# Scores by two row groups of TensorE with the mask written by TensorE, and the first norm divided over three engines

### What does this kernel compute?

```python
# layer 1: x (32 sequences, 64 tokens, 128 = 16 heads of 8)
qkv = src.reshape(B, S, H, 8).transpose(0, 2, 1, 3)
attn = sliding_attn(qkv, qkv, qkv, w=32)          # softmax(q k + band mask) v, no projections
x = layernorm(src + attn, ln1_g, ln1_b)           # "the first norm"
ff = max(x @ W1 + b1, 0) @ W2 + b2
out = layernorm(x + ff, ln2_g, ln2_b)             # then x = layernorm(x + out)
# layer 2: q from x, k and v from ctx, each with a projection; window of 16 keys; output projection
# last layer: 7 of 64 tokens of each sequence are selected; rmsnorm, rope, attention, mlp, scattered back
```

### What was edited?

The features are laid out by two row groups of 64 rows, each with 32 features of each of the two sequences. The head mask has 4 columns for 8, the spread on GpSimd gives 512 columns for 1024, and the scores of a tile are four matmuls of 64 rows and 256 columns for two of 128 rows and 512 columns; each row group writes a bank of its own. TensorE writes the mask of every tile with two bfloat16 matmuls; ScalarE's mask writes and their semaphore are gone. What fills the features (`build_quad`, `project`, `queries_out`) works on 32 rows at a time, so it has twice as many instructions. In the first norm GpSimd adds the residual, VectorE keeps the statistics and computes the shift, ScalarE scales, and GpSimd multiplies by the weight and adds the bias a quad at a time, after its own last spread. ScalarE turns the first quad out only after it has scaled all tiles; TensorE computes the keys and values of the first quad ahead of the first feed-forward matmul, and the transposes of the first quad leave the end of the attention.

```diff
@@ -58,7 +59,7 @@
     npad = np.where(pos < W - 1, np.minimum(pos + 1, W - 1 - pos), 0)
     c["npad"] = npad[:, None]
     c["pad_ceiling"] = np.where(npad > 0, 0.0, -NEG)[:, None]
-    c["head_of_row"] = ((p % 64)[:, None] // HD == np.arange(8)[None])
+    c["head_of_row"] = ((p % 32)[:, None] // HD == np.arange(HG)[None])
     c["earlier_row"] = p[:, None] < p[None, :]
     c["ones"] = np.ones((P, P))
     c["fold"] = pos[:, None] == k[None]
...
@@ -323,6 +324,15 @@
         block = ctx.enter_context(nc.Block())
+        RG_B = ((0, 0), (0, 1), (1, 0), (1, 1))
+
+        def rows_of(rg, b):
+            at = 64 * rg + 32 * b
+            return slice(at, at + 32)
+
+        def own_q(rg, b, t, n):
+            return q_diag[rows_of(rg, b), t:t + n, :, 64 * b:64 * b + 64]
+
         def head_view(ap):
             return ap.rearrange("p (h k) -> p h k", k=S)
...
@@ -333,13 +343,13 @@
         def att_spread(pool, s, n, before=None, after=None, mult=nc.gpsimd.tensor_tensor, first=0):
-            hm = con_at("head_of_row")[:, None, :, None].to_broadcast([P, 2, 8, S])
+            hm = con_at("head_of_row")[:, None, :, None].to_broadcast([P, 2, HG, S])
             for i in range(first, n):
                 if before:
                     before(i)
                 if i >= 2:
                     pool.wait_ge(s["scores"], i - 1)
-                mult(k_heads[:, i % 2], k_comp[:, i, :, None, :].to_broadcast([P, 2, 8, S]),
+                mult(k_heads[:, i % 2], k_comp[:, i, :, None, :].to_broadcast([P, 2, HG, S]),
                                         hm, ALU.mult).then_inc(s["spread"], 1)
                 if after:
                     after(i)
...
@@ -349,26 +359,28 @@
             def put_mask(bk):
-                nc.tensor.matmul(bank[:, bk, :], mask_lhs, mask_of(bk // 2), start=True, stop=False)
+                nc.tensor.matmul(bank[:, bk, :], mask_lhs, mask_of(bk // 2), start=True, stop=True)
             def scores(i):
                 if have_q:
                     have_q(i)
-                if i < 2 and seed:
-                    put_mask(2 * i)
-                    put_mask(2 * i + 1)
+                if seed:
+                    if i >= 2:
+                        pe.wait_ge(s["shifted"], i - 1)
+                    put_mask(2 * (i % 2))
+                    put_mask(2 * (i % 2) + 1)
                 elif i == 0:
                     put_mask(1)
                     put_mask(2)
-                elif not seed:
+                else:
                     put_mask(3)
                 pe.wait_ge(s["spread"], i + 1)
-                if i >= 2:
-                    pe.wait_ge(s["seeded"], i - 1)
                 for g in (0, 1):
-                    last = nc.tensor.matmul(bank[:, 2 * (i % 2) + g, :], q_diag[:, i, g],
-                                            k_heads[:, i % 2, g].rearrange("p h k -> p (h k)"),
-                                            start=False, stop=True, skip_group_check=i >= 2)
+                    for rg in (0, 1):
+                        r = slice(64 * rg, 64 * rg + 64)
+                        last = nc.tensor.matmul(bank[:, 2 * (i % 2) + rg, g * 256:(g + 1) * 256], q_diag[r, i, g],
+                                                k_heads[r, i % 2, g].rearrange("p h k -> p (h k)"),
+                                                start=False, stop=True, skip_group_check=True)
                 last.then_inc(s["scores"], 1)
             def turn(i):
...
@@ -408,12 +420,7 @@
                 if i >= 2:
                     weigh(i - 2)
-        def att_act(act, s, n, pad, mask, beside=None):
-            def put_mask(i):
-                act.wait_ge(s["shifted"], i - 1)
-                nc.scalar.copy(bank[:, 2 * (i % 2):2 * (i % 2) + 2, :].rearrange("p a (h k) -> p (a h) k", k=S),
-                               mask[:, None, :].to_broadcast([P, H, S])).then_inc(s["seeded"], 1)
-
+        def att_act(act, s, n, pad, beside=None, also=None):
             def evac(i):
                 act.wait_ge(s["transposed"], i + 1)
                 if i >= 2:
...
@@ -430,11 +437,14 @@
                     nc.scalar.activation(pad_exp[:, i % 4], neg_max0[:, i % 4], ACT.Exp).then_inc(s["pad"], 1)
                 act.wait_ge(s["shifted"], i + 1)
                 nc.scalar.activation(probs[:, i % 2], probs[:, i % 2], ACT.Exp).then_inc(s["exp"], 1)
-                if i + 2 < n:
-                    put_mask(i + 2)
+                if also:
+                    also(i)
             if beside:
                 beside()
             evac(n - 1)
+            if also:
+                for i in range(n, n + 12):
+                    also(i)
         def att_dve(dve, s, n, pad, link, also=None, beside=None):
...
@@ -615,13 +625,23 @@
                     pool.wait_ge(s_k_in[i // 4], 16)
             def norm1(i):
+                t = i - 4
+                if t == 0:
+                    pool.wait_ge(s_x, 16)
+                if 0 <= t < NT:
+                    pool.wait_ge(att["self"]["taken"], t + 1)
+                    tt(work[:, t], work[:, t], x_tok[:, t], ALU.add).then_inc(s_norm1["summed"], 1)
                 if i % 4 == 3 and 0 <= (i - 11) // 4 < NQ:
                     rstd_of(pool, ln["ln1"], (i - 11) // 4, link)
                 if i == 14:
                     pool.wait_ge(s_w, 16 * N_W)
-                q = (i - 16) // 4
-                if i % 4 == 0 and 0 <= q < NQ:
+                q = (i - 18) // 4
+                if i % 4 == 2 and 0 <= q < NQ:
+                    side = x_side[:, 4 * q:4 * q + 4]
+                    pool.wait_ge(s_norm1["scaled"], 4 * q + 4)
+                    link(tt(side, side, rows[:, 0:1].to_broadcast([P, 4, D]), ALU.mult))
+                    tt(side, side, rows[:, 1:2].to_broadcast([P, 4, D]), ALU.add).then_inc(ln["ln1"]["y"], 4)
                     pool.wait_ge(ln["ln1"]["y"], 4 * q + 4)
                     tt(with_b2[:, 4 * q:4 * q + 4], x_side[:, 4 * q:4 * q + 4], rows[:, 4:5].to_broadcast([P, 4, D]),
                        ALU.add).then_inc(s_side, 1)
...
@@ -735,14 +755,8 @@
             pe.wait_ge(s_con, 16)
             pe.wait_ge(s_setup, 3)
             mb = lambda j: (lambda i: mask_bf[:, j, None, :].to_broadcast([P, 8, S]))
-            def turn_first(k):
-                if k == 0:
-                    pe.wait_ge(att["self"]["shifted"], NT - 1)
-                    ln_pe(pe, ln["ln1"], 0, x_side, 1)
-
             att_pe(pe, att["self"], NT, ident_bf[:, :], mb(0), True,
-                   lambda i: pe.wait_ge(s_built, 2 * (i // 4) + 1), lambda i: pe.wait_ge(s_built, 2 * (i // 4) + 2),
-                   turn_first)
+                   lambda i: pe.wait_ge(s_built, 2 * (i // 4) + 1), lambda i: pe.wait_ge(s_built, 2 * (i // 4) + 2))
             pe.wait_ge(att["self"]["taken"], NT)
...
@@ -750,8 +764,9 @@
             def project(w, src, bk, q):
                 sv = src[:, q * 512:(q + 1) * 512].rearrange("p (t b s) -> p t b s", b=2, s=S)
                 for g in (0, 1):
-                    for b in (0, 1):
-                        last = mm(bank[b * 64:(b + 1) * 64, bk, g * 256:(g + 1) * 256], w[:, g * 64:(g + 1) * 64],
+                    for rg, b in RG_B:
+                        at = rg * 64 + g * 32
+                        last = mm(bank[rows_of(rg, b), bk, g * 256:(g + 1) * 256], w[:, at:at + 32],
                                   sv[:, :, b, :], start=True, stop=True)
                 return last
...
@@ -768,6 +783,8 @@
                 last.then_inc(s_kv, 1)
             pe.wait_ge(s_w, 16 * N_W)
+            keys_values(0)
+            ln_pe(pe, ln["ln1"], 0, x_side)
             for q in range(NQ):
                 pe.wait_ge(ln["ln1"]["yT_out"], q + 1)
                 for f in range(FC):
...
@@ -777,7 +794,8 @@
                         .then_inc(s_h, 1)
                 if q + 1 < NQ:
                     ln_pe(pe, ln["ln1"], q + 1, x_side)
-                keys_values(q)
+                if q >= 1:
+                    keys_values(q)
                 pe.wait_ge(s_hT, FC * q + FC)
                 if q >= 1:
                     pe.wait_ge(ln["ln2"]["stats"], 4 * q)
...
@@ -1082,10 +1100,17 @@
             link = Chain(act, s_act)
             A, cp = nc.scalar.activation, nc.scalar.copy
-            att_act(act, att["self"], NT, False, con_at("band"), lambda: ln_act(act, ln["ln1"], 0, 1))
+            def norm1(i):
+                t = i - 12
+                if 0 <= t < NT:
+                    act.wait_ge(s_norm1["shift"], t // 4 + 1)
+                    A(x_side[:, t], work[:, t], ACT.Identity, bias=var_e[:, t:t + 1], scale=rstd[:, t:t + 1])\
+                        .then_inc(s_norm1["scaled"], 1)
+            att_act(act, att["self"], NT, False, also=norm1)
             act.wait_ge(s_w, 16 * N_W)
             act.wait_ge(s_moe["zeroed"], 16)
+            ln_act(act, ln["ln1"], 0)
             def keys_out(q):
                 act.wait_ge(s_kv, q + 1)
...
@@ -1108,10 +1133,10 @@
             def queries_out(q):
```

(72 more changed lines are left out.)

### What did one profiled run look like?

How to read it: one execution, slowest core, us unless ns; L and a number is a source line. 1 busy time by engine, 2 the same in 40 slices (tenths; PEclk the granted TensorE clock), 3 DMA queues, 4 the chain that set the end, 5 groups by cost and what they waited for, 6 DMA issues and landing times.

```text
span 531.1 us, 7617 instructions
## 1 busy us (share of the span) xinstructions
PE 379.1 (71%) x2833; PEld 269.9 (51%) x2833; DVE 321.1 (60%) x950; ACT 208.7 (39%) x324; POOL 214.7 (40%) x213
## 2 busy tenths in 40 slices
PE   1798797899687899976129938982465557896782
PEld 0455465677435565665115635751344446893552
DVE  6688787867866888775930000011788788755415
ACT  0556555334454677632024323320555323023322
POOL 7444342624355444120566556753352201620003
PEclk9999899799987999996558988987587755679788
DMA  7992000000000000002001111112300000000002
GB/s 271 414 378 67 1 1 2 2 2 1 1 1 0 1 2 2 2 21 59 1 30 51 35 46 40 51 44 82 102 2 0 0 2 0 1 1 0 1 0 80
DMA packets 17716, 23.85 MB, mean 45 GB/s; under 512 B 2320, under 2 KB 13712, under 8 KB 17040
## 3 DMA queue, kind: packets, MB, share of 16 engines
q1 hardware_dynamic: 15632, 19.17, 10.3%
q0 software_dynamic: 2048, 4.20, 2.6%
HBM read 17.07 MB, written 6.29 MB: 44 GB/s over the span
## 4 chain that ended last, share of the span: by engine, by line
PE 47%; DVE 27%; ACT 8%; issue 6%; POOL 6%; another core or an unknown queue 2%; DMA 2%; SPq 0%; DVEq 0%; POOLq 0%; ACTq 0%
PE bank L369 8%; PE bank L878 6%; PE bank L885 5%; PE bank L392 5%; PE bank L379 4%; DVE probs L475 4%; ACT probs L432 3%; DVE neg_max L446 2%; PE bank L776 2%; PE bank L786 2%; POOL rstd L520 2%; PE bank L535 2%; POOL probs L659 2%; DVE x_tok L497 1%
## 5 line engine op out<-in xcount | busy, mean ns | idle before, releaser
L342 POOL TENSOR_TENSOR k_heads<-k_comp,con 128x1024 f32<-128x1024 f32 x32 | 61.0, 1908 | 73.5 <-PE bank L369 73.4
L369 PE MATMUL bank<-k_heads,q_diag 128*128 128x512 f32 x136 | 72.8, 661 | 0.4 <-DVE k_heads L342 0.4
L446 DVE TENSOR_REDUCE neg_max<-bank 128x16 f32<-128x1024 f32 x34 | 41.6, 1223 | 34.6 <-PE bank L369 34.5
L519 POOL TENSOR_SCALAR var_e<-mv 128x4 f32<-128x4 f32 x32 | 8.5, 267 | 125.8 <-DVE mv L1500 56.0
L379 PEld LDWEIGHTS bank<-con,probs 128*128 128x128 f32 x272 | 31.5, 147 | 49.7 <-ACT probs L432 45.5
L432 ACT ACTIVATE probs<-probs 128x1024 f32<-128x1024 f32 x34 | 35.9, 1057 | 52.7 <-DVE probs L475 52.6
L379 PE MATMUL bank<-con,probs 128*128 128x128 f32 x272 | 38.5, 287 | 25.2 <-ACT probs L432 25.2
L1480 DVE TENSOR_TENSOR probsT<-bank,mb 128x512 f32<-128x512 f32 x7 | 4.8, 692 | 75.4 <-remote 42.8
L535 PE MATMUL bank<-con,x_tok 128*128 128x128 f32 x80 | 20.8, 358 | 37.6 <-DVE x_tok L497 21.9
L421 ACT COPY probsT<-bank 128x1024 f32<-128x1024 f32 x34 | 34.4, 1013 | 24.0 <-PE bank L379 24.0
L878 PE MATMUL bank<-probs,mw 128*128 128x512 f32 x64 | 33.7, 676 | 12.8 <-ACT probs L1154 9.6
(11 more groups left out here) (271 smaller groups left out, 750.5 us busy)
## 6 DMA issues: line engine op xcount, KB each, us to landing
mw<-in_mw SPq DMA_DIRECT2D x2, 2048.0 KB, 14.7
choice_rows<-hT SPq DMA_DIRECT2D x1, 2048.0 KB, 13.5
con<-in_const SPq DMA_DIRECT2D x1, 1328.5 KB, 11.1
k_comp<-in_k_self SPq DMA_DIRECT2D x4, 256.0 KB, 5.7
hT<-in_v_self SPq DMA_DIRECT2D x4, 256.0 KB, 5.9
x_tok<-in_x SPq DMA_DIRECT2D x1, 1024.0 KB, 8.8
ctxT<-in_ctxT SPq DMA_DIRECT2D x1, 1024.0 KB, 8.6
token_rows<-x_tok SPq DMA_DIRECT2D x4, 256.0 KB, 2.3
```

The costliest lines, as they stand in the source:

```text
L342: mult(k_heads[:, i % 2], k_comp[:, i, :, None, :].to_broadcast([P, 2, 8, S]), hm, ALU.mult).then_inc(s["spread"], 1)
L369: last = nc.tensor.matmul(bank[:, 2 * (i % 2) + g, :], q_diag[:, i, g], k_heads[:, i % 2, g].rearrange("p h k -> p (h k)"), start=False, s ...
L446: have_m = link.mark(nc.vector.tensor_reduce(m, sc, AX, ALU.max, negate=True))
```

### How long did it take before?

| | |
|---|---|
| time, median of 3 (us) | 533.53 |
| the profiled execution's own time (us) | 533.38 |
| its span (us) | 531.1 |
| TensorE clock granted, mean | 0.838 |
| busy: TensorE matmul, weight load | 379.1 (71%), 269.9 (51%) |
| busy: VectorE, ScalarE, GpSimd | 321.1 (60%), 208.7 (39%), 214.7 (40%) |
| chain that ended last | TensorE 47%, VectorE 27%, ScalarE 8%, GpSimd 6% |
| scores L369, 136 records | 72.8 us busy |
| ScalarE's mask writes L414, 28 | 28.2 us busy |
| GpSimd's head spreads L342, 32 | 61.0 us busy |

### What did the forecast say?

The self attention was taken as bound by a loop over two tiles, not one engine; -14 - 4 - 1.5 + 4 + 2 + 11 = -2.5 us, leaning a little lower, gave 529.5 us, range 518 to 540.

### Did it help?

The edit cost 2.0% of the run time.

| | before | after |
|---|---|---|
| time, median of 10 (us) | 537.58 (532.23 to 539.61) | 549.05 (542.89 to 554.73) |
| ratio to before, 95% interval | 1 | 1.0204 (1.0149 to 1.0259) |
| profiled execution: span (us), clock granted | 531.1, 0.838 | 546.0, 0.812 |
| matmuls busy, VectorE, ScalarE, GpSimd (us) | 379.1, 321.1, 208.7, 214.7 | 378.4, 295.9, 194.8, 203.1 |

The change makes the kernel 2% slower, though VectorE, ScalarE and GpSimd are busy for less time than before and TensorE's matmuls for no more; only its weight loads grew, from 269.9 to 276.4 us. Some executions of every kernel here are 1 to 3% longer than the others, and the ratios compare the shorter ones only, so they can differ from the ratio of two medians.

What follows compares the result with a forecast made beforehand.

Steps and rivals of the forecast that it cites:

- the gain of the self attention: Self attention loop: scores with mask from 1.93 to about 1.45, 1.3 us moved off; 1.8 us per two tiles, about 14 us.
- That term of the prediction: End of self attention: GpSimd's queue delays the feed-forward layer about 13 us; keys and values fill 2, loss 11 us.
- the keys and values of the first quad: Between self attention and feed-forward layer: computing them fills 2 us of the roughly 13 us delay.
- the query evictions of the cross attention: On ScalarE: query evictions double, adding about 2 us exposed.
- The copies into q_diag: On VectorE: four copies per quad for two, 0.675 us each, some 4 us more.
- The row groups overlap: Scores: if row groups overlap like the key projection's column groups (1.01 us), scores take about 1.0 us.
- the strongest way to slower: Both attentions: row groups do not overlap, scores and mask take 2.4 us, about 1 us lost per two tiles; 542 us.
- The cross attention: Cross attention: only the scores' 0.5 us per two tiles is gained, about 4 us.
- The last part of the kernel: Last attention: its two last tiles give a gain of about 1.5 us.

### Why was the prediction wrong?

Expected were 529.5 us, with a change of less than 2%; measured were 549.05 against 537.58, 2% slower (1.5 to 2.6) and outside the range of 518 to 540.

**The main cause of the slower kernel is the gap behind the self attention.** The first feed-forward matmul started 0.3 us after the last tile was taken and now starts 16.6 us after it, because after its last spread GpSimd must work through two quads of weight, bias and side operations (eight of about 1.26 us) and two rstd steps (1.05 each) before ScalarE may scale the last quad, and ScalarE turns the first quad out only after that. With the norm put back alone the gap was 0.3 us again and the kernel took 530.4 us for 549.05; with the norm divided alone the gap of 16.6 appeared in the old kernel, which then took 542.4, 1.7% more than before. With four of the eight operations moved behind the norm it shrank to 10.9. The gap would not have made the kernel slower if the gain of the self attention had come: with the copies into q_diag spread over three steps and the gap left as it was, the kernel took 531.6 us, no more than before (ratio 0.9949).

**That term of the prediction was sound, and a little small.** It named this queue and gave 13 us for the gap; 16.6 were measured. It took off about 2.5 us for what overlaps with the last tile, but GpSimd began the first of the eight operations at 97.34 us, only 0.9 before the last tile was taken. Missing were also the steps between the engines (the "issue" pieces of the chain, some 1.5 us together) and an operation of VectorE on 4 columns beside GpSimd that took 1.23 us, where it took 0.13 at its shortest. The forecast then subtracted 2 us for the keys and values of the first quad, computed in the gap, and added 2 for the query evictions of the cross attention, so it had no change between the first feed-forward matmul and the first maximum of the cross attention; that stretch was 0.8 us longer, and no run separates the two.

**The step that failed is the gain of the self attention, "about 14 us off", less 4 for the copies.** Measured were 2 us lost. At the high clock the loop has the length that was forecast: scores 1.06 us (1.0 was forecast), masks 0.54 (0.4), a tile 3.74 us for 4.66. That is partly luck: the forecast shortened a path that runs through VectorE, ScalarE and TensorE, and did not add up TensorE's own steps, which are now the whole of the tile (1.09, 1.04, 0.54 and 1.06 us, with no wait between them). Overlooked with it was that a loop in which TensorE waits less is also one in which TensorE's clock counts for more. In the trace of the kernel after the clock was at 1.2 GHz in three stretches, 27 us together, each behind a wait of TensorE for the exponential during a lump of copies on VectorE; in the kernel before one such stretch of 7 us lay in the same part, behind a wait of 2.89 us. At 1.2 GHz a tile took 6.8 us, bound by TensorE alone, so four tiles lost about 3 us each. With 12 useless matmuls put in each of the three waits, and nothing moved, the last tile came 10.3 us earlier and the kernel took 535.1 us; with the same copies given out over three steps it came 13.7 us earlier and the kernel took 531.6. Against the kernel before these ends are 8.3 and 11.7 us earlier, about the gain of 10 that was forecast. These marks are of one profile each, and with only side operations behind the loop moved the same mark lay 5 us earlier too; the medians, of ten and eleven runs, 2.2% and 2.5% under the changed kernel by the ratios, are clear of that scatter.

The Trainium skill, TensorE: Matmul & The Clock Gate, Part 1, says that "the default state is throttled, and activity releases the throttle". The fill agrees: the granted clock from 15 to 86 us was 0.97 with it, and 0.83 from 15 to 96 without.

**The waits were longer.** In the three steps with copies TensorE waited 2.44, 2.68 and 2.86 us in the kernel after, and the clock fell behind each; in the kernel before it waited 1.45, 1.86 and 2.89 us, and the clock fell behind the last one only. The waits of the whole stage hide this (13.5 us in ten before, 11.5 in eight after). That they grew because TensorE now reaches the copies sooner, and because four copies take 0.3 us more than two, is argued and not measured.

**Not settled:** what else decides. With the norm divided alone a wait of 2.29 us was followed by the high clock and one of 1.86 by 3.4 us of the low one, so the length of the wait is not all. No run separates it from the work around it.

**The copies into q_diag were mis-sized.** Four for two were put at 0.675 us each; copies of 32 rows took 0.41 us each, so a quad cost 0.3 us more, not 1.35. Together with the two copies of v_pair they are one lump of 2.5 us in a step; the harm came from the wait of TensorE in it and the clock behind it, not from the 0.3 us.

**The row groups overlap**, and the strongest way to slower (that they would not, 542 us) was not what made it slower. Eight records of 64 rows and 256 columns took 1.06 us where four of 128 rows and 512 columns took 1.93. Both stream 2048 columns, so the two row groups ran side by side for nearly all of the time. The Trainium skill, TensorE: Matmul & The Clock Gate, Part 3 (Packing small matmuls), tells that matmuls in different tiles of the array run concurrently; these numbers agree. The forecast had read this from the key projection, where eight records on two column groups took 1.01 us, and the reading held.

**The cross attention gave 6.6 us** where 4 were forecast: two tiles took 7.8 us (204.24 to 212.01) for 8.6 (192.29 to 200.90), at the high clock throughout. From its first to its last maximum it took 64.5 to 68.5 us in the six profiles of kernels with the new scores and 71.4 and 73.4 in the two with the old ones, so the gain is clear of the scatter. With the norm back and the copies spread out, so without the gap and with half as much low clock in the self attention (about 14 us by its mean of 0.91, for 27), the rest of the change took the kernel to 526.35 us, 2.3% (1.6 to 3.1) under before.

**The last part of the kernel**, where a gain of 1.5 us was expected from the last attention, was 2.4 us longer instead (310.6 for 308.3 us). Neither is shown: the same code behind the cross attention took 308.2, 303.7, 304.9 and 310.0 us in the profiles of four of the kernels above, so the scatter is larger than either figure.

### What carries over to other kernels?

Follow a moved piece of work to its new queue and write that queue out in order to the point where the next stage may start: work that hid in a loop can end up as 16 us in which TensorE mostly waits. When a loop is shortened until TensorE is nearly always its limit, look for the regular steps in which TensorE still pauses (here one long step in four) and price the tiles behind them at the low clock. Spreading the long step's work over its neighbours, with no operation saved, was worth 2.5% here (531.6 us for 549).

### What was not expected of the hardware?

Useless matmuls made the kernel faster: 36 of them, about 8 us of TensorE's time, brought 2.2%.

VectorE can be held up by GpSimd. VectorE's shift of 128x4, which took 0.13 us at its shortest, took 1.22 us when it started just behind a GpSimd operation, and both ended within 0.02 us of each other. The timeline of the kernel after:

```profile
111.37 1.26 POOL L643 TENSOR_TENSOR x_side<-x_side,rows 128x512 f32<-128x512 f32 x1
111.43 1.22 DVE L1313 SCALAR_TENSOR_TENSOR var_e<-mv,rstd 128x4 f32<-128x4 f32 x1 [5.69 <-POOL rstd L530]
```

The residual sum of the kernel before (128x128 on VectorE) shows it too: 0.23 us at its shortest, 0.80 when it started at 69.08 us in the middle of GpSimd's spread (67.82 to 69.73), behind which it ended. GpSimd was not held up in turn: its operation took 1.26 us each time, beside the shift or not. So part of what the change took off VectorE was not work but this wait. The Trainium skill, GPSIMD Engine Reference, section 1 (Specifications), says that the two share SBUF interfaces, with contention where VectorE reads two SBUF inputs; both operations here read two.
